# A pair's softmax probabilities: TensorE transposes replaced by 32x32 block transposes on VectorE and a round trip through HBM

## The chip, the core and the metric

The kernel runs on one core of a Trainium2 chip. The metric is device time in microseconds (us) of one execution of the whole program, the median of several. The engines are PE (TensorE, matrix products), DVE (VectorE), ACT (ScalarE) and POOL (GpSimd); SP (SyncE) only issues transfers, which 16 DMA engines carry out. Each engine works through its own instructions in the order of the program, and semaphores tie the engines together.

## What is computed

An audio tower on 64 sequences of 374 frames and 128 channels, in fp32: four rounds of a token mixer, pooling of two frames into one (187 tokens), an attention layer with 8 heads, and a top-1 mixture of 8 experts. The part that the change touches is the attention:

```python
h = _L0_tok_ref(x, ...)                        # mixer, 187 tokens a sequence
input = _layernorm(h)
scores = einsum('bnd,hde,bme->bhnm', input, Q, input)
w = softmax(scores, axis=-1)
weighted = einsum('bhnm,bmd->bhnd', w, input)
out = einsum('bhnd,hdk->bhnk', weighted, V)    # 8 heads of 16
h = h + out.transpose(0, 2, 1, 3).reshape(B, N, H * K)
h = h + _L0_ffn_ref(_layernorm(h), ...)        # 8 experts, one for each token
```

The scores come out with a query in each partition. The product with the values sums over the keys, so it wants the probabilities with a key in each partition: they have to be transposed.

## The kernel before

The kernel has two stages. The first works on pairs of sequences (32 pairs; the two sequences of a pair are "halves", each 187 tokens in a field of 192 columns); the second works on 101 tiles of 128 rows, sorted by expert, and is not touched.

In the first stage an iteration `it` of `step` carries five pairs at once, each one stage further: pair `a = it + 2` in the mixer, `b = it + 1` in pooling, layer norm and queries, `c = it` in the scores and exponentials, `d = it - 1` in the end of its attention and the second layer norm, `e = it - 2` in the choice of the expert. Each iteration has 12 steps (`n` = 0 to 11). Every engine has its own `step` function with the same 12 steps, and the order of the lines in it is the order in which that engine works; nothing is reordered.

A step `n` has one block of scores: two matmuls on PE (`scores_of`, L930), the row maximum on DVE (L734) and two exponentials on ACT (L543) into `prob`. Three steps make a head pair: first half, the remaining 59 rows of both halves, second half. Then PE transposes the probabilities with an identity matrix (`probs_T`, L949 and L950, three transposes of 128x128 a step) into one of two banks of PSUM, and DVE (L729) and ACT (L518, L523) copy them to `pT0` and `pT1` in SBUF. `weighted` (L962, L966) multiplies them with the values, for four heads at a time: `weighted(c, 0)` at step 9 and `weighted(d, 1)` at step 3 of the next iteration. DVE also copies the eight blocks of queries of a pair from PSUM (`qx_copy`, L662).

After `weighted(d, 1)` pair d goes on: copies of the result (L668), transposes of the heads, `merge` (L636 to L645), the layer norm on DVE, `rstd2` on POOL at step 8 (L429, L431, behind the three indirect transfers of L459 at step 7), the normalised rows on DVE at step 9 (L775), and SP stores the rows in `row_store` with five transfers (L323): 128 rows, 64 rows, 5 rows, 59 rows and 128 rows of 1 KB each. The next pair's frames (`xin`, L318) are the only other transfer that SP issues in an iteration. POOL's other work are the squares (L406) and sums (L446) of the mixer.

## Time and profile before

| What | us |
|---|---|
| median of three runs (1638.29 to 1641.49) | 1639.25 |
| the profiled execution | 1635.0 |
| its span, first to last instruction | 1633.3 |
| PE busy in the span | 1567.6 (96%) |
| DVE busy | 985.5 (60%) |
| POOL busy | 895.4 (55%) |
| ACT busy | 857.8 (53%) |

The first stage takes about the first 1145 us of the span, the second the rest. The shares are averages over both. PE counts as busy from a matmul's start to its modelled end, and matmuls overlap, so durations of PE instructions do not add up; the distances of their starts do. What lies between the span and the execution's time (1.7 us) is outside of the program's instructions.

### The profile page before, as it was taken

What the parts mean: (1) busy time and instruction counts of PE and PEld (TensorE: products, weight loads), DVE (VectorE), ACT (ScalarE), POOL (GpSimd) and SP (SyncE); (2) the same over time, 40 slices, a digit from 0 to 9 for tenths busy, and PEclk for the clock granted to TensorE, in tenths of its full rate; (3) what the DMA queues carried; (4) which work ended last, traced back from release to release, by engine and by line L of the source; (5) the groups of instructions that cost most, each with busy time, mean ns of one, the idle gap of its engine ahead of it and who ended that gap; (6) DMA issues with size and microseconds to landing.
All of it is one profiled execution on the core that took longest, in us unless ns stands there. A gap on an engine that the chain in (4) does not pass through costs nothing.

```text
span 1633.3 us, 40824 instructions
## 1 busy us (share of the span) xinstructions
PE 1567.6 (96%) x12077; PEld 1340.0 (82%) x12078; DVE 985.5 (60%) x2782; ACT 857.8 (53%) x2002; POOL 895.4 (55%) x1086
## 2 busy tenths in 40 slices
PE   6999999999999999999999999994699999999997
PEld 2787887877878778887788878883699999999997
DVE  2567777777777777777777777786233333333332
ACT  4566666666666666666666666642223322233331
POOL 6555666656666566665666656633244444444442
PEclk9999999999999999999999999997799999999999
DMA  3001000010010000001000010000455555555541
GB/s 131 11 20 30 20 21 25 23 28 19 19 26 22 28 19 19 25 23 28 19 19 24 23 28 20 11 21 20 138 158 160 159 159 157 157 155 157 156 149 50
DMA packets 75191, 101.21 MB, mean 62 GB/s; under 512 B 27365, under 2 KB 39786, under 8 KB 75008
## 3 DMA queue, kind: packets, MB, share of 16 engines
q1 hardware_dynamic: 63408, 81.78, 17.0%
q0 software_dynamic: 11152, 18.46, 3.7%
q8 instruction: 31, 0.51, 0.2%
q14 instruction: 24, 0.20, 0.1%
q10 hardware_dynamic: 576, 0.27, 0.1%
HBM read 82.24 MB, written 19.68 MB: 62 GB/s over the span
## 4 chain that ended last, share of the span: by engine, by line
PE 93%; DVE 2%; DMA 1%; POOL 1%; issue 1%; ACT 0%; SPq 0%; POOLq 0%; DVEq 0%; ACTq 0%
PE side_ps L869 21%; PE score_ps L930 14%; PE side_ps L899 7%; PE bank L1071 6%; PE score_ps L1071 6%; PE bank L1092 6%; PE bank L1080 6%; PE bank L1096 6%; PE bank L949 5%; PE side_ps L901 3%; PE bank L962 3%; PE bank L950 2%; PE bank L966 2%; PE bank L874 2%; PE side_ps L874 1%; PE side_ps L909 1%
## 5 line engine op out<-in xcount | busy, mean ns | idle before, releaser
L406 POOL TENSOR_TENSOR sq<-xl 128x374 f32<-128x374 f32 x256 | 206.4, 810 | 231.4 <-ACT xl L508 228.2
L543 ACT ACTIVATE prob<-score_ps,neg_max 128x187 f32<-128x187 f32 x756 | 272.5, 414 | 65.5 <-DVE neg_max L734 62.9
L930 PE MATMUL score_ps<-xnT,qx 128*128 128x187 f32 x1512 | 304.5, 324 | 0.0
L734 DVE TENSOR_REDUCE neg_max<-score_ps 128x2 f32<-128x374 f32 x378 | 206.5, 546 | 156.6 <-PE score_ps L930 149.3
L930 PEld LDWEIGHTS score_ps<-xnT,qx 128*128 128x128 f32 x1512 | 245.9, 190 | 38.6 <-issue 0.6
L474 POOL DMA_INDIRECT z<-row_store,tile_ids x101 | 103.6, 1026 | 232.8 <-DVE h_raw L846 215.3
L869 PE MATMUL side_ps<-sq,w_out_c 128*128 128x374 f32 x496 | 206.2, 497 | 5.9 <-POOL sq L406 5.1
L446 POOL TENSOR_TENSOR z_sum<-z_sum,z 128x374 f32<-128x374 f32 x192 | 185.4, 979 | 42.4 <-ACT z L508 41.3
L662 DVE COPY qx<-side_ps 128x384 f32<-128x384 f32 x256 | 142.5, 556 | 106.2 <-PE side_ps L901 95.9
L508 ACT ACTIVATE xl<-side_ps,b_in_sb 128x374 f32<-128x374 f32 x248 | 142.1, 573 | 118.6 <-PE side_ps L869 113.7
L508 ACT ACTIVATE z<-side_ps,b_out_sb 128x374 f32<-128x374 f32 x248 | 142.5, 574 | 96.4 <-PE side_ps L869 93.0
L573 ACT ACTIVATE sq<-bank 128x512 f32<-128x512 f32 x101 | 60.3, 597 | 203.8 <-PE bank L1071 203.8
L869 PE MATMUL side_ps<-xl,w_in_sb 128*128 128x374 f32 x372 | 157.9, 506 | 0.3
L899 PE MATMUL side_ps<-xnT,q_sb 128*128 128x256 f32 x512 | 155.5, 385 | 2.5 <-DVE qx L662 2.3
L833 DVE SCALAR_TENSOR_TENSOR sq<-sq,bank 128x512 f32<-128x512 f32 x101 | 69.5, 688 | 135.8 <-ACT sq L573 135.8
L949 PE MATMUL bank<-ident,prob 128*128 128x128 f32 x768 | 146.7, 273 | 0.8 <-ACT prob L543 0.8
L949 PEld LDWEIGHTS bank<-ident,prob 128*128 128x128 f32 x768 | 104.0, 141 | 39.1 <-issue 20.6
L459 POOL DMA_INDIRECT lists<-ids,place_i x96 | 98.1, 1022 | 59.3 <-issue 36.5
L481 POOL DMA_INDIRECT out_rows<-h_raw,tile_ids x101 | 102.8, 1018 | 44.1 <-issue 33.3
L846 DVE TENSOR_TENSOR h_raw<-z,bank 128x128 f32<-128x128 f32 x101 | 29.1, 288 | 158.0 <-PE bank L1096 158.0
L579 ACT ACTIVATE xl<-bank 128x512 f32<-128x512 f32 x101 | 60.3, 597 | 119.8 <-PE bank L1080 119.8
L899 PEld LDWEIGHTS side_ps<-xnT,q_sb 128*128 128x128 f32 x512 | 89.8, 190 | 37.9 <-DVE qx L662 5.3
(149 smaller groups left out, 3205.8 us busy)
## 6 DMA issues: line engine op xcount, KB each, us to landing
up_w<-in_w SPq DMA_DIRECT2D x202, 256.0 KB
xin<-in_xT SPq DMA_DIRECT2D x32, 374.0 KB, 3.0
row_store<-rows SPq DMA_DIRECT2D x64, 128.0 KB
w_sb<-in_w SPq DMA_DIRECT2D x1, 2048.0 KB, 9.7
row_store<-rows SPq DMA_DIRECT2D x32, 64.0 KB
row_store<-rows SPq DMA_DIRECT2D x32, 59.0 KB
tile_ids<-lists SPq DMA_DIRECT2D x101, 0.5 KB
z<-row_store,tile_ids POOLq DMA_INDIRECT x101, 2.8
```

The source lines that it names most:

```text
L406: gp.tensor_tensor(sq[i][:, h, :], xl[i][:, h, :], xl[i][:, h, :], ALU.mult).then_inc(s["squared"], 1)
L446: gp.tensor_tensor(z_sum[:, h, :], left[:, h, :], right[:, h, :], ALU.add)\
L474: gp.indirect_dma_start(got[n % BANKED][:, :], None, row_store, bass.IndirectOffsetOnAxis(ap=tile_ids[n % LISTED][:, :], axis=0), bounds_c ...
L508: act.activation(dst[:, h, :], mix_bank(a, u)[:, 0:FRAMES], ACT.Tanh, bias=bias[:, i:i + 1])\
L543: e = act.activation(prob[hp % 2][:, row, half * SECOND:half * SECOND + TOK], scores_in(c, n)[:, t, :], ACT.Exp, bias=neg_max[:, n % 4, t: ...
L662: dve.tensor_copy(qx[p][:, j // 2, :, HALF * (j % 2):HALF * (j % 2) + HALF], src).then_inc(s["qx_ok"], 1)
L734: dve.tensor_reduce(neg_max[:, n % 4, :], scores_in(c, n), AX.X, ALU.max, negate=True)\
L869: pe.matmul(mix_bank(a, u)[:, 0:FRAMES], w[:, i, :], rhs[:, h, :], start=True, stop=True)\
L899: pe.matmul(out[:, :, main:main + 128], q_sb[:, j, :], xnT[p][:, :].rearrange("p (t n) -> p t n", t=RT)[:, 0::2, :], start=True, stop=True)
L930: v = pe.matmul(out[:, t, :], q, xnT[p][:, half * SECOND:half * SECOND + TOK], start=True, stop=True)
L949: pe.transpose(dst[:, h, 0:128], p[:, h, first:first + 128], ident[:, :])
L1071: m = pe.matmul(up_ps[2 * i + n % 2][:, c * 128:c * 128 + 128], up_w[slot][:, i, c * 128:c * 128 + 128], xgT[n % 2][:, :], start=True, sto ...
```

## The change

PE no longer transposes probabilities. The 12 steps of a pair are put into another order: four blocks of the first half, four of the remaining rows, four of the second half. The exponentials are written into three tiles of 128 x 1536 (one of each kind). DVE transposes each block of 128 x 384 in blocks of 32x32 (`turn`), one step after its exponentials, into three tiles `turned`. In these a partition holds a key of a block of 32 keys, and the four groups of 32 partitions hold four blocks of queries, so the pieces still have to change partitions. That is done by transfers through a scratch tensor in HBM (`prob_store`): one store of 768 KB for the first half, four stores of 192 KB for the remaining rows, one store of 768 KB for the second half; then for each half six loads of 192 KB, each of 32 keys into 32 partitions. All of them are issued by SP, in chunks of 1 KB (512 bytes in the four stores), with waits on landed stores ahead of the loads.

Both products with the values now lie in the iteration after the scores: `weighted(d, 0)` (first half) at step 1 and `weighted(d, 1)` (second half) at step 5. The copies of queries move from DVE to ACT, which no longer copies probabilities. The mixer has two banks of PSUM in turn. On DVE, PE and POOL the steps of pair d and e move: `rstd2` from POOL's step 8 to 10, the normalised rows from DVE's step 9 to 11, the transposes of them from PE's step 10 to step 0 of the next iteration. Scores have 192 columns for 187 (the five fields between are filled with tokens once more, and their weight in the values is zero). The number of iterations is the same.

The core of the diff:

```diff
@@ SP
+            def main_out(c, kind, p, done):
+                sp.dma_start(prob_store[2 * p + kind // 2, :, 0:128, :].rearrange("k r x -> r k x"),
+                             turned[kind].rearrange("r (k x) -> r k x", k=KB)).then_inc(s[done], 16)
+            def rest_out(c, p):
+                for half in range(2):
+                    cols = slice(half * (ROW // 2), (half + 1) * (ROW // 2))
+                    for j in range(2):
+                        sp.dma_start(prob_store[2 * p + half, :, 128:HALF, 128 * j:128 * j + 128].rearrange("k r x -> r k x"),
+                                     turned[1][64 * j:64 * j + 64, cols].rearrange("r (k x) -> r k x", k=KB))\
+                          .then_inc(s["rest_out"], 16)
+            def probs_in(half, p, done):
+                main, rest = (0, 4) if half == 0 else (2, 0)
+                for tile, at, k, n in ((pT0[:, half], 0, main, 4), (pT1[half], 64 * half, rest, 2)):
+                    for j in range(n):
+                        sp.dma_start(tile[at + 32 * j:at + 32 * j + 32, :, :, :].rearrange("o a h x -> o a (h x)"),
+                                     prob_store[2 * p + half, k + j, :, :].rearrange("(a o) x -> o a x", o=32))\
+                          .then_inc(s[done], 16)
             def step(it, par):
-                a, d = it + 2, it - 1
+                a, c, d = it + 2, it, it - 1
                 nxt = a + 1
+                if runs(d):
+                    wait(sp, s["pv_mm"], d * 2)
+                    wait(sp, s["mainB_out"], d * 16 + 16)
+                    wait(sp, s["rest_out"], d * 64 + 64)
+                    probs_in(1, 1 - par, "pT1_in")
                 if runs(a) and (not isinstance(nxt, int) or nxt < PAIRS):
                     ...
                     sp.dma_start(xin[:, :, :], src.rearrange("p (a n) -> p a n", a=2)).then_inc(s["xin_loaded"], 16)
+                if runs(c):
+                    wait(sp, s["pT0_in"], (c - 1) * 96)
+                    wait(sp, s["pT1_in"], (c - 1) * 96)
+                    wait(sp, s["turned_ok"], c * STEPS + 4)
+                    main_out(c, 0, par, "mainA_out")
+                    wait(sp, s["turned_ok"], c * STEPS + 8)
+                    rest_out(c, par)
+                    wait(sp, s["pv_mm"], d * 2 + 1)
+                    wait(sp, s["mainA_out"], c * 16 + 16)
+                    wait(sp, s["rest_out"], c * 64 + 64)
+                    probs_in(0, par, "pT0_in")
                 if runs(d):
                     wait(sp, s["xn2_ok"], d * RT + RT)
                     for t, lo, hi, at in ((0, 0, 128, 0), (1, 0, 64, 128), (1, 64, SECOND - 128, HALF + TOK),
                                           (1, SECOND - 128, 128, HALF), (2, 0, 128, 256 - SECOND + HALF)):
                         sp.dma_start(row_store[bass.ds(d * COLS + at, hi - lo), :], rows[lo:hi, t, :])\
                           .then_inc(s["rows_stored"], 16)
+                if runs(c):
+                    wait(sp, s["turned_ok"], c * STEPS + 12)
+                    main_out(c, 2, par, "mainB_out")
@@ POOL
-                    if n == 8 and runs(d):
+                    if n == 10 and runs(d):
                         wait_apart(gp, s["mean2"], d * RT + RT, s["filled"])
@@ DVE
+            def turn(q, n):
+                wait(dve, s["exp_ok"], q * STEPS + n + 1)
+                if n % 4 == 0:
+                    sent, dmas = (("mainA_out", 1), ("rest_out", 4), ("mainB_out", 1))[n // 4]
+                    wait(dve, s[sent], q * dmas * 16)
+                dve.transpose(block_view(turned, n), block_view(prob, n)).then_inc(s["turned_ok"], 1)
             ...
                         dve.tensor_reduce(neg_max[:, n % 4, :], scores_in(c, n), AX.X, ALU.max, negate=True)\
                            .then_inc(s["max_ok"], 1)
+                    if n == 0 and runs(d):
+                        turn(d, STEPS - 1)
+                    if n > 0 and runs(c):
+                        turn(c, n - 1)
             ...
+                    if n == 6 and runs(d):
+                        wait(dve, s["pv_mm"], d * 2 + 2)
+                        weighted_copy(0)
+                        weighted_copy(1)
+                    if n == 6 and runs(e):
                         place_rows(e)
             ...
-                    if n == 9 and runs(d):
+                    if n == 11 and runs(d):
                         wait(dve, s["rstd2_ok"], d + 1)
                         for t in range(RT):
                             dve.tensor_scalar(rows[:, t, 0:D], rows[:, t, D:2 * D], mv2[:, t, 0:1],
                                               rstd2[:, t:t + 1], ALU.subtract, ALU.mult).then_inc(s["xn2_ok"], 1)
@@ PE
+            def weighted(q, half, p):
+                ...
+                wait(pe, s["pT0_in" if half == 0 else "pT1_in"], q * 96 + 96)
+                cols = slice(half * HALF, half * HALF + HALF)
+                for g, ps in enumerate((pv_ps, pv2_ps)):
+                    for weights, probs in ((xv[p], pT0[:, half]), (xv_tail[p], pT1[half])):
+                        for j in range(4):
+                            h = 4 * g + j
+                            v = pe.matmul(ps[32 * j:32 * j + VW, cols], weights[:, half, h, :],
+                                          probs[:, :, h % 2 * 4 + h // 2, :], ...)
             ...
+                    if n == 0 and runs(e):
+                        wait(pe, s["xn2_ok"], e * RT + RT)
+                        three_transposes(lambda t: d_ps[:, t * 128:t * 128 + 128],
+                                         lambda t: rows[:, t, 0:D], s["xn2_tr"])
+                    if n == 1 and runs(d):
+                        weighted(d, 0, 1 - par)
             ...
-                    if n == 3 and runs(d):
+                    if n == 5 and runs(d):
                         weighted(d, 1, 1 - par)
             ...
-                    if m == 2 and runs(c):
-                        main_T(c, hp, 0)
-                    if m == 1 and runs(q):
-                        tails_T(q, two)
```

## Rows read from the trace of the kernel before

**Rows 1.** Busy us (instructions) of each engine by stretch; granted clock, DMA share, GB/s.

```profile
600.00:700.00 100.00, 99.98 (x735) 80.39 (x734) 74.39 (x225) 65.50 (x156) 63.19 (x80) 1.00 0.09 23
...
1200.00:1300.00 100.00, 100.00 (x899) 100.00 (x898) 36.32 (x65) 29.98 (x66) 45.26 (x45) 1.00 0.53 158
```

**Rows 2.** The chain of waits over one pair, 534.7 to 568.7 us, by line.

```profile
by line: PE side_ps L869 32.7%; PE score_ps L930 23.2%; PE side_ps L899 10.2%; PE bank L949 7.7%; PE side_ps L901 5.2%; PE bank L962 4.6%; PE bank L950 3.9%; PE bank L966 3.8%; PE bank L874 2.9%; PE side_ps L909 2.0%; PE side_ps L874 1.9%; 
```

**Rows 3.** Timeline of PE: start us, length us, what; the second weighted product's start.

```profile
91.86 0.53 PE L962 MATMUL bank<-pT,xv 128*32 128x192 f32 x8
...
568.72 0.53 PE L962 MATMUL bank<-pT,xv 128*32 128x192 f32 x8
...
1075.34 0.53 PE L962 MATMUL bank<-pT,xv 128*32 128x192 f32 x8
...
1101.47 0.53 PE L962 MATMUL bank<-pT,xv 128*32 128x192 f32 x8
...
1118.22 0.53 PE L962 MATMUL bank<-pT,xv 128*32 128x192 f32 x8 [0.60 <-ACT pT L523]
```

**Rows 4.** Groups by line, 400 to 800 us: busy us, mean ns.

```profile
L729 DVE COPY pT<-bank 128x384 f32<-128x384 f32 x47 | 26.0, 553 | 0.0
...
L662 DVE COPY qx<-side_ps 128x384 f32<-128x384 f32 x96 | 53.4, 556 | 35.1 <-PE side_ps L901 31.0 <-issue 1.6
...
L523 ACT ACTIVATE pT<-bank 128x384 f32<-128x384 f32 x47 | 23.0, 489 | 0.0
```

**Rows 5.** The chain in order of time: start us, us to the next.

```profile
544.47 0.64 PE score_ps L930 x4
...
545.10 0.22 PE bank L949 x2
...
545.32 0.11 PE bank L950
```

**Rows 6.** Timeline of DVE: the normalised rows in the loop, and near its end.

```profile
585.73 2.67 DVE L775 TENSOR_SCALAR rows<-rows,mv,rstd 128x128 f32<-128x128 f32 x3
...
1112.55 0.86 DVE L775 TENSOR_SCALAR rows<-rows,mv,rstd 128x128 f32<-128x128 f32 x3 [1.23 <-POOL rstd L431]
```

**Rows 7.** Timeline of POOL over half a pair in the loop.

```profile
580.70 1.12 POOL L459 DMA_INDIRECT lists<-ids,place_i  x1 [0.64 <-issue]
...
584.75 0.89 POOL L431 TENSOR_TENSOR rstd<-ve,minus_half 128x3 f32<-128x3 f32 x1
...
585.62 1.92 POOL L446 TENSOR_TENSOR z_sum<-z_sum,z 128x374 f32<-128x374 f32 x2
...
587.51 1.57 POOL L406 TENSOR_TENSOR sq<-xl 128x374 f32<-128x374 f32 x2
```

**Rows 8.** Timeline of SP: transfers issued, start us, us, how many.

```profile
520.56 3.10 SPq L323 DMA_DIRECT2D row_store<-rows  x5
...
531.25 0.38 SPq L318 DMA_DIRECT2D xin<-in_xT  x1
...
554.53 3.30 SPq L323 DMA_DIRECT2D row_store<-rows  x5
```

**Rows 9.** DMA rates in 40 slices: 554 to 562, then 521 to 523 us.

```profile
GB/s 0 0 0 0 0 0 36 323 287 10 0 174 164 16 0 15 20 20 20 0 15 82 276 169 82 77 36 26 26 26 20 26 20 0 0 0 0 0 0 0
...
GB/s 0 0 0 0 0 0 0 20 164 348 348 348 348 348 348 185 144 21 0 0 0 0 0 0 0 143 184 205 164 205 266 41 124 41 21 21 0 0 0 0
```

**Rows 10.** DMA view: 526 to 527.2 us; a load's median us to landing.

```profile
DMA packets 30, 0.03 MB, mean 24 GB/s; under 512 B 2, under 2 KB 30, under 8 KB 30
...
xin<-in_xT SPq DMA_DIRECT2D x1, 374.0 KB, 3.1
```

**Rows 11.** Busy us by stretch, 2 us each; columns as in Rows 1.

```profile
34.00:36.00 2.00, 0.45 (x2) 0.00 (x0) 0.79 (x2) 0.57 (x1) 1.92 (x4) 1.00 0.00 2
...
38.00:40.00 2.00, 2.00 (x5) 0.81 (x4) 0.00 (x0) 0.95 (x2) 1.19 (x2) 0.51 0.00 0
...
40.00:42.00 2.00, 1.45 (x5) 0.98 (x4) 0.51 (x1) 0.57 (x1) 1.07 (x2) 0.63 0.00 0
```

More of the change, by code:

```diff
@@ L54 @@
 SECOND = 2 * 192 - TOK
+KB = HALF // 32
+PADS = HALF - TOK
 HD = 16
@@ L924, in scores_of @@
                 for t in range(2):
-                    half = t if m == 1 else m // 2
-                    if m == 1:
+                    half = t if kind == 1 else kind // 2
+                    if kind == 1:
                         q = qx[p][:, hp, half, 128:256]
@@ L993, in step @@
                     hp, m = divmod(n, 3)
-                    q, two = (d, 3) if hp == 0 else (c, hp - 1)
                     if m == 0 and runs(a):
```

261 lines of the change are left out of this document (114 added, 147 removed).

## The prediction

> **What bounds the kernel now.** I read first the busy time by stretches. In the loop of the first stage PE is busy 99.98 of 100 us at the full clock (2.4 GHz), DVE 74, ACT 66, POOL 63, and the DMA engines are almost free (0.09); in the second stage, which the change leaves alone, PE is also full [rows 1]. Then the chain of waits over one pair: all that it names is PE, and the share that can be removed is there, 7.7% and 3.9% for the transposes of L949 and L950 [rows 2]. The starts of the second weighted product give the period: 568.72 - 91.86 = 476.9 us for 14 pairs, 34.1 us; from the first pair (91.86) to the thirtieth (1075.34) it is 983.5 us, 33.9 a pair, since the mixer ends earlier [rows 3]. So the first stage is 32 periods of a full PE, and what PE loses in work is won, unless something else now takes longer than PE.
>
> **What leaves PE.** 36 transposes a pair at 0.11 us from start to start [rows 5] are 3.96 us, which is 11.6% of 34 [rows 2]. Added: 24 score matmuls with 5 more columns; 0.64 us carry 2 x 187 columns [rows 5], so 24 x 5 x 1.7 ns = 0.2 us. The weighted products keep their 32 matmuls. PE's own floor is 34.0 - 3.96 + 0.2 = 30.3 us a pair.
>
> **DVE and ACT.** DVE loses 4 copies of probabilities and 8 of queries, 12 x 0.555 = 6.7 us [rows 4], and gains 12 transposes of the same 128x384. The trace has no such transpose. Bounds are 0.29 and 0.89 us for a third of it, the 128x128 fp32 work from SBUF to SBUF of L775 without and with POOL beside it, 0.86 and 2.67 us for 384 columns [rows 6]; the copies of 384 columns, 0.555 us, lie between [rows 4], have the same shape and one source, and I take them. Then DVE stays at 25.4 us a pair (74.4% of 34.1) plus some 0.4 for the two extra additions in pooling: under PE's floor. The Trainium skill (Vector Engine (DVE) Microarchitecture Reference, "3.8 The reshape front-end and per-opcode configuration") says that the transposing front end sustains one element per cycle per lane; no run here shows it, and the sum by it would be the same. ACT loses 8 copies of 0.489 us [rows 4] and gains 8 of queries: even.
>
> **The new path.** The second half's probabilities have to go through HBM between step 11 of one iteration and step 5 of the next. I take t = 0 at the start of `weighted(d, 1)` and follow the pair until the next one can start.
>
> (1) To the end of the normalised rows: now 588.40 - 568.72 = 19.7 us, over six steps (step 3 to 9) [rows 3, 6]. In the new order it is six steps again (5 to 11). PE is 2 us quicker over these, but POOL's `rstd2` now stands behind two pairs of sums and one of squares: the place of the experts known at about 6.2 (two scores, two copies of the result and five small operations on DVE), three indirect transfers 584.75 - 580.70 = 4 us, 1.92 + 1.57 + 1.92, then 1.2 [rows 7]: 17 us, and 2.67 for the rows themselves beside POOL's next sums, 19.7. Without that neighbour they take 0.86 [rows 6], so 18.0 to 19.7; I take 19.7, as in the loop.
>
> (2) SP issues in the order of its program. The store of the second half (`main_out(c, 2)`) stands behind the five stores of the normalised rows. DVE's last transpose of pair c is done about 1 us after these rows, but SP needs 3.1 to 3.3 us to issue the five [rows 8], beginning 0.2 us after the rows' end. And one of them, 59 rows, moves on a single DMA engine: behind the burst the rate falls to 20 to 26 GB/s [rows 9], 24 GB/s in the window of its end [rows 10], and the last packet comes at 560.6, 6.1 us after the first issue, or 527.2, 6.6 after it [rows 8 to 10]. I take 6.4.
>
> (3) The store's 768 packets of 1 KB are 48 for each engine. On the engine that is late they queue behind: 48 x 1 KB at 24 GB/s = 2.1 us, and 0.4 for the landing (0.2 to 1.0, a part of the 2.0 below). The 15 others are done earlier and don't count. The store lands at 19.7 + 0.2 + 6.4 + 2.1 + 0.4 = 28.8.
>
> (4) SP then issues six loads, 1.18 MB. A load of 374 KB takes 3.1 us from issue to landing [rows 10]; at the best rate of a store, 348 GB/s, its bytes take 1.1, so 2.0 us are fixed. At 348 GB/s the six would take 2.0 + 3.4 = 5.4. But each load reaches only 32 partitions. The nearest row is the store of 64 partitions, which follows the one of 128 in the same view: 164 to 205 GB/s against 348 with the engines just as busy [rows 9]. At 195 it is 2.0 + 6.1 = 8.1. I take 7.6, near the slow end, since that row has the same fault in kind. Issue (six at 0.38 to 0.66 [rows 8]) is hidden under this. The Trainium skill (SBUF — State Buffer, "Door 1: The DMA port swizzle (why `[64,N]` ≈ `[32,N]`)") speaks against the change here: 32 partitions in a row reach 8 of the 16 ports, as 64 do, and it gives 189 GB/s for such a transfer. The trace's 64-partition store agrees (164 to 205); by the page's figure the term would be an estimated 8.2, without the rule 5.4.
>
> The period by this path is 28.8 + 0.1 + 7.6 = 36.5 us. PE's path beside it: PE waits in step 0 for the normalised rows (19.7), and from their transposes to `weighted(d, 1)` has 11.3 us of work (7 mixer matmuls of 0.63, 5 scores of 0.65, values 0.66, the first weighted product 1.4, gate and the rest 1.5), so it arrives at 31.0. The trip has 11.3 us of cover and takes 16.8; PE stands still for 5.5 us in every pair.
>
> The other trip (remaining rows out, first half in) starts after DVE's transpose at about 8.3: four stores of 64 partitions, 786 KB at 195 GB/s, 4.0 + 2.0, then loads 7.6, is 22; `weighted(d, 0)` comes to PE at 22. It fits barely, and what it lacks falls into the wait at step 5 anyway. `xin` is issued behind the loads and needed an iteration later: no cost. DMA work is 4.7 MB a pair, about 20 of 36 us at these rates; it is the order, not the bandwidth, that costs.
>
> **The sum.** 29 periods of 36.5 are 1058.5 against 983.5: +75. The last two gaps have no mixer: the rows are ready 1113.41 - 1101.47 = 11.9 after the product [rows 3, 6], so 11.9 + 16.8 = 28.7 each, against 26.1 and 16.8 now [rows 3]: +14.5. Start and drain I leave equal. The profiled execution took 1635.0 us (0.3% under the median 1639.25; span 1633.3): 1635 + 90 = 1725. The sum turns from gain to loss at a period of 33.4. Its ends: 18.0 + 0.2 + 6.1 + 2.1 + 0.2 + 0.1 + 5.4 = 32.1 (1598) and 19.7 + 0.2 + 6.6 + 2.1 + 1.0 + 0.1 + 8.1 = 37.8 (1763).
>
> **Rivals.**
> The trip is hidden. The place is step 5; it decides where the trip from the normalised rows to the landed loads is under 11.3 us. The period is then 31.0, 29 x -2.9 = -84, the last gaps 23.2 each, +3.5: 1555, faster. For it: DMA engines idle nine tenths of the loop. Against it: the trip is two transfers one after the other with 2.0 us fixed each, and even without the late engine (issue 3.3 + 0.4, 2.3 of bytes) and with full-rate loads it is about 13 (1600). Chance for all of 1550 to 1630: 0.18.
>
> The clock falls as well. After a stretch with PE busy 0.45 of 2 us the granted clock is 0.51 and 0.63 in two later ones [rows 11], that is partly at 1.2 GHz; those cost 2 x 0.49 + 2 x 0.37 = 1.7 us of PE's time. A stall of 5.5 us in each pair could do the same, just on the path from the weighted product to the next rows: up to 1.7 x 29 = 49 us more, 1775. For it: the same length of idling. Against it: PE idles for shorter pieces in the beginning with the clock full. Chance 0.18.
>
> VectorE's transposes are slow. It decides from 0.55 + (36.5 - 25.8) / 12 = 1.4 us each; at L775's rate beside POOL (2.67) DVE has 51 us a pair and the kernel takes over 2100. Against it: one source, as a copy. Chance 0.05.
>
> **Chances.** The round trip as summed, 1640 to 1770: 0.55; clock 0.18; transposes 0.05; hidden or nearly 0.18; a period so near 33.4 that nothing is seen, 0.04. A measurement of this kernel can tell about 0.2% (3 us) from no change. Faster 0.18, same 0.04, slower 0.78. The range of 1600 to 1800 leaves out most of the hidden case and the far end of the clock and of the transposes, a tenth on each side.
>
> **What would show it.** Right: starts of `weighted(d, 1)` 35 to 38 us apart; PE idle 4 to 7 us ahead of it, released by a DMA; SP's store of the second half issued some 3 us after the rows; the loads of 32 partitions at half the rate of the stores of 128; DVE's transposes near 0.5 us. Wrong: PE busy all through with a period near 31 (hidden); DVE busy all through (transposes); PE idle mostly ahead of step 1 (the other trip); a granted clock below 1.00 in the loop says the second rival.

## The result, and the profile after

The changed kernel takes 1924.53 us (median of 4, 1920.30 to 1929.99) against 1638.77 for the kernel before on the same chips: a ratio of 1.1744, interval 1.1703 to 1.1786. The forecast was 1725 us, 1600 to 1800. The sign was right; the size was not, and the range missed it.

The page of the changed kernel: PE's busy time; the chain that ended last, by engine and by line; and the group of the weighted products.

```profile
PE 1581.3 (82%) x10925; PEld 1287.5 (67%) x10926; DVE 1068.4 (55%) x2846; ACT 841.4 (44%) x2002; POOL 886.1 (46%) x1086
...
PE 42%; DMA 36%; SPq 13%; issue 4%; DVE 3%; POOL 1%; ACT 1%; POOLq 0%; ACTq 0%; DVEq 0%
DMA prob_store<-turned 26%; DMA pT<-prob_store 9%; SPq L336 7%; PE bank L1100 5%; PE score_ps L1100 5%; PE bank L1109 5%; PE bank L1121 5%; PE bank L1125 5%; PE score_ps L984 4%; PE bank L1001 4%; PE side_ps L923 3%; SPq L369 3%; SPq L327 3%; PE side_ps L953 2%; PE bank L923 2%
...
L1001 PE MATMUL bank<-pT,xv 128*32 128x192 f32 x1024 | 88.6, 421 | 201.8 <-DMA pT<-prob_store 201.8
```

Where [rows 2] named only PE, half of the chain is now transfers (36%) and their issue on SP (13%). The largest piece is not the loads (`pT<-prob_store`, 9%) but the stores (`prob_store<-turned`, 26%). In the loop the stretch that answers to [rows 1] has PE at 83 of 100 us and a granted clock of 0.90:

```profile
600.00:700.00 100.00, 83.40 (x514) 62.49 (x514) 64.73 (x180) 51.37 (x126) 49.02 (x63) 0.90 0.61 123
```

The starts of the second weighted product [rows 3] give the bookkeeping of the profiled execution, span 1928.2 us: first pair 94.7, then 29 periods of 42.42 us, two last gaps of 44.7 and 44.2, and 514.5 behind them. My sum had 91.9, 29 of 36.5, two of 28.7, and 515.1. Of the 205 us between them, 172 are the period and 31 the last two gaps. So the question is what makes a period 5.9 us longer than summed. SP's timeline of one pair (start us, us, what) begins 8.9 us after the weighted product at 475.7:

```profile
484.58 2.89 SPq L327 DMA_DIRECT2D prob_store<-turned  x4
497.38 2.75 SPq L336 DMA_DIRECT2D pT<-prob_store  x6
500.43 2.60 SPq L369 DMA_DIRECT2D row_store<-rows  x5
503.13 0.40 SPq L319 DMA_DIRECT2D prob_store<-turned  x1
509.56 2.76 SPq L336 DMA_DIRECT2D pT<-prob_store  x6
512.69 0.36 SPq L353 DMA_DIRECT2D xin<-in_xT  x1
```

The four stores of the remaining rows are issued at 484.58, and SP can issue the loads that wait for them only at 497.38: 12.8 us here, 12.3 in the median, where my sum had 6.0. Until then SP stands in that wait, and behind it, in program order, lie six loads (2.75 us of issue), the stores of the normalised rows and the store of the second half. The rows were ready at 497.2; their stores begin 3.3 us later. Then the second half's store takes 6.4 us (503.13 to 509.56), and its loads 8.1 in the median, both near the sum. The longest pieces of the chain of waits over the next pair (product at 518.41) say the same; the normalised rows of my step 1 are not on it:

```profile
529.33 10.39 DMA prob_store<-turned
545.62 6.54 DMA prob_store<-turned
554.58 5.32 DMA pT<-prob_store
```

A second thing shows on DVE, which I had not looked for. These are two groups by line (busy us, mean ns), then the two additions of one pair on DVE's timeline:

```profile
L726 DVE STREAM_TRANSPOSE turned<-work 128x384 f32<-128x384 f32 x384 | 218.4, 569 | 3.9
...
L704 DVE TENSOR_TENSOR rows<-h_res,attn 128x192 f32<-128x192 f32 x64 | 128.3, 2004 | 4.5
```

```profile
485.19 0.36 DVE L704 TENSOR_TENSOR rows<-h_res,attn 128x192 f32<-128x192 f32 x1
...
487.99 4.07 DVE L704 TENSOR_TENSOR rows<-h_res,attn 128x192 f32<-128x192 f32 x1
```

The new transpose takes 0.569 us, as summed (0.555). But one of the two equal additions of the merge takes 4.07 us instead of 0.36. It starts inside a run of six operations on POOL (sums and squares) and ends at 492.06, just behind the run's end at 491.82 (POOL's timeline):

```profile
482.84 1.11 POOL L508 DMA_INDIRECT lists<-ids,place_i  x1 [1.21 <-DVE place_i L775]
484.26 0.97 POOL L508 DMA_INDIRECT lists<-ids,place_i  x1 [0.30 <-issue]
485.54 0.97 POOL L508 DMA_INDIRECT lists<-ids,place_i  x1 [0.31 <-issue]
486.52 1.93 POOL L495 TENSOR_TENSOR z_sum<-z_sum,z 128x374 f32<-128x374 f32 x2
488.39 1.58 POOL L455 TENSOR_TENSOR sq<-xl 128x374 f32<-128x374 f32 x2
489.92 1.90 POOL L495 TENSOR_TENSOR z_sum<-z_sum,z 128x374 f32<-128x374 f32 x2
```

The third thing is where PE waits, and its clock. PE's timeline has the longer wait (in brackets) ahead of the first weighted product, not the second:

```profile
504.97 0.87 PE L1001 MATMUL bank<-pT,xv 128*32 128x192 f32 x8 [5.24 <-DMA pT<-prob_store]
...
518.41 0.53 PE L1001 MATMUL bank<-pT,xv 128*32 128x192 f32 x8 [0.65 <-DMA pT<-prob_store]
```

Both trips are late at once. The first half's in this pair: 8.9 + 12.8 + 7.6 for its loads is 29.3, and after the first product PE works for 12.8 us, the first 6 of them at a lower clock (below), so it is ready for the second at 42.1. The second half's loads release it at 42.7, 0.65 us later. The stall ahead of the first product is followed by a lower clock, the third column from the end of each stretch (1.00 is 2.4 GHz, 0.50 is 1.2 GHz).

```profile
475.70:478.70 3.00, 2.99 (x41) 2.41 (x42) 0.92 (x2) 1.07 (x3) 0.83 (x1) 1.00 0.68 241
502.70:505.70 3.00, 0.73 (x12) 0.49 (x16) 0.00 (x0) 0.00 (x0) 0.00 (x0) 0.71 1.10 292
505.70:508.70 3.00, 3.00 (x30) 1.63 (x23) 0.00 (x0) 0.00 (x0) 0.00 (x0) 0.50 0.46 160
508.70:511.70 3.00, 3.00 (x13) 2.40 (x13) 1.05 (x2) 0.86 (x2) 0.00 (x0) 0.65 0.37 107
```

### The profile page after: what moved, and what is told of

It is laid out like the page before. It is cut to its first block, busy times and chain, and to the rows that moved or that the text cites. A ratio compares the mean times of both kernels' runs of the same rounds, so it can differ in the third digit from the quotient of the medians.

```text
span 1928.2 us, 38838 instructions
## 1 busy us (share of the span) xinstructions
PE 1581.3 (82%) x10925; PEld 1287.5 (67%) x10926; DVE 1068.4 (55%) x2846; ACT 841.4 (44%) x2002; POOL 886.1 (46%) x1086
## 4 chain that ended last, share of the span: by engine, by line
PE 42%; DMA 36%; SPq 13%; issue 4%; DVE 3%; POOL 1%; ACT 1%; POOLq 0%; ACTq 0%; DVEq 0%
DMA prob_store<-turned 26%; DMA pT<-prob_store 9%; SPq L336 7%; PE bank L1100 5%; PE score_ps L1100 5%; PE bank L1109 5%; PE bank L1121 5%; PE bank L1125 5%; PE score_ps L984 4%; PE bank L1001 4%; PE side_ps L923 3%; SPq L369 3%; SPq L327 3%; PE side_ps L953 2%; PE bank L923 2%
## 5 line engine op out<-in xcount | busy, mean ns | idle before, releaser
L794 DVE TENSOR_REDUCE neg_max<-score_ps 128x2 f32<-128x384 f32 x378 | 208.0, 550 | 397.8 <-PE score_ps L984 397.6
L591 ACT ACTIVATE work<-score_ps,neg_max 128x192 f32<-128x192 f32 x756 | 277.2, 423 | 168.3 <-DVE neg_max L794 148.3
L984 PE MATMUL score_ps<-xnT,qx 128*128 128x192 f32 x1512 | 331.0, 344 | 3.5 <-ACT work L591 3.3
L1001 PE MATMUL bank<-pT,xv 128*32 128x192 f32 x1024 | 88.6, 421 | 201.8 <-DMA pT<-prob_store 201.8
L726 DVE STREAM_TRANSPOSE turned<-work 128x384 f32<-128x384 f32 x384 | 218.4, 569 | 3.9
L1001 PEld LDWEIGHTS bank<-pT,xv 128*32 128x32 f32 x1024 | 35.8, 131 | 217.4 <-issue 108.9
L563 ACT ACTIVATE qx<-side_ps 128x384 f32<-128x384 f32 x256 | 126.9, 496 | 105.7 <-PE side_ps L955 105.3
L557 ACT ACTIVATE z<-side_ps,b_out_sb 128x374 f32<-128x374 f32 x128 | 73.8, 577 | 203.6 <-PE side_ps L923 203.3
L704 DVE TENSOR_TENSOR rows<-h_res,attn 128x192 f32<-128x192 f32 x64 | 128.3, 2004 | 4.5
L923 PE MATMUL side_ps<-sq,w_out_c 128*128 128x374 f32 x256 | 118.8, 549 | 7.7 <-POOL sq L455 7.7
```

What stands on the lines that cost most here:

```text
L591: e = act.activation(dst, scores_in(c, n)[:, t, :].rearrange("p (k x) -> p k x", k=KB), ACT.Exp, bias=neg_max[:, n % 4, t:t + 1])
L704: dve.tensor_tensor(rows[:, :, D + 64 * g:D + 64 * g + 64], h_res[p][:, :, 64 * g:64 * g + 64], attn[:, :, :].rearrange("p (t h) v -> p t ...
L726: dve.transpose(block_view(turned, n), block_view(prob, n)).then_inc(s["turned_ok"], 1)
L794: dve.tensor_reduce(neg_max[:, n % 4, :], scores_in(c, n), AX.X, ALU.max, negate=True)\
L923: pe.matmul(mix_bank(u)[:, 0:FRAMES], w[:, i, :], rhs[:, h, :], start=True, stop=True)\
L984: v = pe.matmul(out[:, t, :], q, xnT[p][:, half * HALF:half * HALF + HALF], start=True, stop=True)
```

## The experiments

All ratios are to the kernel before, run beside on the same chip. That kernel took 1634.5 to 1648.5 us on the chips of the runs (e1 to e4, e5 to e8, e9 to e12, e13 to e15, and e16 with e17 each shared a chip), so runs of different groups are compared by their ratios, not by their times. The period is from the first pair's second weighted product to the thirtieth's, over 29, in the profiled execution. The diffs are shortened: `...`, or words in place of code, stand for what is left out.

| run | what | us | ratio, 95% interval | period |
|---|---|---|---|---|
| after | the change | 1924.5 | 1.1744, 1.1703 to 1.1786 | 42.4 |
| e1 | remaining rows stored in 1-KB rows | 1921.8 | 1.1750, 1.1711 to 1.1788 | 42.0 |
| e2 | each such store into HBM of its own | 1926.1 | 1.1753, 1.1722 to 1.1784 | 42.4 |
| e3 | second half's store ahead of the rows' | 1860.7 | 1.1346, 1.1323 to 1.1369 | 40.3 |
| e4 | loads wait for no store | 1757.6 | 1.0736, 1.0702 to 1.0771 | 37.2 |
| e5 | scattered writes write nothing | 1844.8, one run | only the first stage compares | 40.3 |
| e6 | scattered writes late | 2073.1 | 1.2631, 1.2607 to 1.2655 | 47.7 |
| e7 | addition with one SBUF source | 1924.1 | 1.1730, 1.1709 to 1.1750 | 42.2 |
| e8 | e6 and e7 | 2070.6 | 1.2647, 1.2607 to 1.2688 | 47.1 |
| e9 | scattered writes early | 1819.6 | 1.1043, 1.1008 to 1.1078 | 38.6 |
| e10 | e9 and e7 | 1819.7 | 1.1034, 1.1000 to 1.1069 | 38.9 |
| e11 | e10 and e3 | 1742.3 | 1.0573, 1.0540 to 1.0606 | 36.0 |
| e12 | e11, remaining rows loaded apart | 1689.6 | 1.0238, 1.0201 to 1.0274 | 34.8 |
| e13 | e10, 20 more matmuls in the stall | 1761.1 | 1.0780, 1.0762 to 1.0798 | 36.9 |
| e14 | e10, loads over 128 and 64 partitions | 1791.4 | 1.0968, 1.0948 to 1.0988 | 37.9 |
| e15 | e12, its loads behind the stores | 1645.3 | 1.0065, 1.0043 to 1.0086 | 33.2 |
| e16 | e15, the writes kept in their place | 1645.6 | 1.0038, 1.0025 to 1.0051 | 33.6 |
| e17 | e16, the rows a step earlier | 1626.2 | 0.9919, 0.9900 to 0.9939 | 32.8 |

**The form of the slow stores.** My first theory blamed the 512-byte pieces.

```diff
-sp.dma_start(prob_store[2 * p + half, :, 128:HALF, 128 * j:128 * j + 128]...   # both stores write halves of one row
+e1: sp.dma_start(prob_store[2 * p + half, 3 * j:3 * j + 3, 128:HALF, :]...     # 1-KB rows
+e2: sp.dma_start(prob_store[2 * p + half, :, 128 + 32 * j:160 + 32 * j, :]...  # 512 bytes, a stretch each
```

> The four stores of the remaining rows write 1-KB rows of HBM, each row by one DMA (three of the six key blocks by one store, three by the other), instead of both writing 512-byte halves of the same rows; the bytes, the 64 partitions and the issues stay, and the order of the data in HBM is no longer that of the loads, so the weighted products see permuted probabilities. Theory A: these stores land 12.2 us after their first issue instead of the 6.0 of my sum because many of their 512-byte packets take 0.3 to 4.9 us, and SP, which stands in the wait for them, sets the period of 42.4 us. Then they land in 6 to 7 us, SP is free for the rows' stores at their end, and the period is 22.5 (rows) + 3.0 (their issue) + 6.4 + 8.0 = 39.5 to 40: 29 x -2.5 = -73, 1835 to 1860 us. Theory B (64 partitions reach only half the ports, and that is why they are slow): nothing moves, 1920 to 1930.

> The four stores of the remaining rows keep their 512-byte pieces, but each writes a stretch of HBM of its own, so that no row of 1 KB is written in halves by two DMAs at the same time; data permuted as in the run with 1-KB rows. If the size of the piece makes the slow packets, the stores still take about 12 us, the period stays 42 to 43 us and the time 1915 to 1930. If two DMAs that write into one KB at the same time make them, the stores land in 6 to 7 us and the time is that of the run with 1-KB rows, 1835 to 1860.

The landing stays at 12.3 and 12.4 us and the time does not move: neither the size of the pieces nor their neighbourhood in HBM is the cause. That first theory fell. Its rival, the 64 partitions, fits these two runs; the runs on the scattered writes decide against it.

**The order on SP.**

```diff
 if runs(c):
+    wait(sp, s["turned_ok"], c * STEPS + 12); main_out(c, 2, par, "mainB_out")
 if runs(d):
     (five stores of the normalised rows)
-if runs(c):
-    wait(sp, s["turned_ok"], c * STEPS + 12); main_out(c, 2, par, "mainB_out")
```

> The store of the second half goes out ahead of the five stores of the normalised rows; all else as in the changed kernel. Theory A with the order on SP: the store is issued 2.8 us earlier and no longer stands behind the single late DMA engine, so it lands 4.5 us after its issue, as the store of the first half does, instead of 6.4. Period 42.6 - 2.8 - 1.9 = 37.9, with part of it lost if the rows or PE's own work come later: 37.9 to 39.8, 1790 to 1850 us. Rival: the period is set by something else (DVE's late rows, PE at the lower clock), and under 1 us a pair comes back: over 1895 us.

2.1 us a pair come back, where 2.8 to 4.7 were expected. The store is issued at 24.1 instead of 27.6, but takes 6.5 us and not 4.5, and the loads behind it take 9.6 instead of 8.1. The first half's loads, issued at 21.3 us after the product, are still moving beside the store, and the stores of the rows now lie ahead of the second half's loads. In e11, where the first half's loads go out at 15.8, the same store takes 4.4 and the loads 9.9.

```diff
-    wait(sp, s["mainB_out"], d * 16 + 16); wait(sp, s["rest_out"], d * 64 + 64)
     probs_in(1, 1 - par, "pT1_in")     # the same for the first half
-    prob_store[2 * p + half, k + j, :, :]
+    xT[32 * j:32 * j + 32, 3072 * half:3072 * half + 3072], every other KB
```

> Each load of probabilities reads the same number of bytes in the same pieces from the kernel's input instead of the stored probabilities and so waits for no store: the stores remain, the round trip is gone as a wait (the weighted products work on other numbers). It tells how much of the 290 us is the trip and how much the new order of the work. Theory A: the period falls to PE's own path, 31 us by my sum, or up to 34 with DVE's late rows: 1555 to 1650. Rival: PE's path from the weighted product to the next rows is longer than I summed (merge behind POOL, lower clock), the period stays over 36 and the time over 1710.

The rival's numbers came: the period is 37.2, not 31. Its reason is one half of the cause. The chain over one pair goes from the product to DVE's merge (the late addition above, 4.15 us there), to the normalised rows, which end at 21.5, and from them to SP, not to PE. SP issues the second half's loads behind the rows' stores all the same (25.3 us after the product), and they take 11.7 us behind that traffic. Being free of a wait did not free the loads of the queue they stand in.

**The scattered writes.** In every run so far, the stores of the remaining rows and POOL's three indirect transfers (of 128 indices each, 4 bytes an index, into the experts' lists) go out together, in the pair above at 484.6 and at 482.8 to 486.5. In the kernel before the indirect transfers met no large transfer [rows 3, 7, 8].

```diff
-e5: ap=place_i[:, t:t + 1]
+e5: ap=no_rows[:, t:t + 1]      # every index past the bound
-e6: if n == 7 and runs(e):
+e6: if n == 11 and runs(e):     # the block of the three transfers
```

> POOL's three indirect transfers a pair get indices that all lie past the bound, so they write nothing into the experts' lists (the second stage then has no rows to gather, and only the first stage, by the starts of the second weighted product, is to be compared). In the trace of the changed kernel and of the runs with 1-KB rows and with stores apart, the slow packets begin when these transfers and the four stores of the remaining rows go out together (both start 7 to 12 us after the weighted product), and the two big stores, which lie elsewhere, have none. Theory C: the slow packets come from the scattered 4-byte writes. Then the four stores land in about 6 instead of 12 us, SP is free at the rows' end, and the period falls from 42.4 to 39 to 40 us. Rival D: the four stores are slow by themselves (64 partitions, four DMAs together): they still take about 12 us and the period stays at 42 to 43.

> POOL issues the three scattered writes at the end of its iteration, some 22 us after the weighted product, instead of ahead of its sums; the rest as in the changed kernel. Theory C: the stores of the remaining rows land 6 us earlier, and POOL's sums no longer run as one block beside DVE's merge, so the 4.07 us of the addition at L704 fall too; slow packets may now show in the loads or the rows' stores. Period 36.5 to 40, 1740 to 1850 us. Rival D: the stores stay at 12 us and the time within 15 us of 1924.

DMA rates in 40 slices, of the changed kernel from 444 to 456 us, then of e5 from 424.9 to 431:

```profile
GB/s 0 123 186 171 138 248 297 148 147 80 15 29 20 19 27 75 104 127 120 21 17 39 70 29 60 34 0 17 10 29 29 26 17 75 72 7 0 0 0 0
```

```profile
GB/s 2 2 0 0 0 0 0 0 0 131 185 188 178 185 144 128 175 255 326 299 272 160 197 212 208 178 168 154 215 245 302 299 245 114 3 0 0 0 0 0
```

The same bytes, by the same four stores: in the one the rate falls after 3 us and then stays at 75 GB/s or less but for one hump (104 to 127); in the other it is 114 or more from the first full slice to the last. SP's timeline of e5, and then of e6:

```profile
424.92 2.99 SPq L327 DMA_DIRECT2D prob_store<-turned  x4
430.47 2.74 SPq L336 DMA_DIRECT2D pT<-prob_store  x6
437.85 2.72 SPq L369 DMA_DIRECT2D row_store<-rows  x5
```

```profile
533.26 2.83 SPq L327 DMA_DIRECT2D prob_store<-turned  x4
538.59 2.75 SPq L336 DMA_DIRECT2D pT<-prob_store  x6
543.70 2.60 SPq L369 DMA_DIRECT2D row_store<-rows  x5
546.42 0.40 SPq L319 DMA_DIRECT2D prob_store<-turned  x1
560.96 2.76 SPq L336 DMA_DIRECT2D pT<-prob_store  x6
```

Without the writes the stores land in 5.6 us (424.92 to 430.47); the period, 40.3, is just above the 39 to 40 expected. POOL still issues the three transfers there, so their issue alone does not slow the stores. With the writes moved to the end of the iteration these stores land in 5.3 us, and the second half's store, which the writes now meet, takes 14.5 (546.42 to 560.96) instead of the 6.4 of the changed kernel. The slow packets follow the writes. Counted from the packet records, over 20 pairs of the loop (packets over 0.3 us, their time summed, between which times after the weighted product nine tenths of them begin):

```
kernel   packets a pair   us summed   10% to 90% begin   first indirect transfer at
before        13.9            6.1         24.2 - 32.1        12.0
after         87.7           95.6         12.6 - 24.6         7.2
e1            85.4          105.2         12.3 - 24.5         7.2
e5            12.6            5.8         17.2 - 36.3         9.1 (writes nothing)
e6            81.0          100.6         25.9 - 39.3        22.2
e9            11.2            5.0         17.1 - 34.2         0.4
e12           90.5          108.2          5.7 - 32.6         2.0
```

That settles the largest cause. e6 as a version was a loss, and my expectation of it wrong: I had named the collision that it walks into and priced it at nothing.

**DVE's addition.**

```diff
-dve.tensor_tensor(attn[:, :, :], tr[:, :, 0:HD], (1 / sum), ALU.mult)
+dve.tensor_tensor(tr[:, :, 0:HD], tr[:, :, 0:HD], (1 / sum), ALU.mult)    # tr lies in PSUM
 dve.tensor_tensor(rows[...], h_res[p][...],
-                  attn[...], ALU.add)
+                  tr[:, :, 0:HD], ALU.add)
```

> The merged heads are multiplied in place in PSUM, so DVE's addition at L704 has one SBUF source beside one in PSUM; the rest as in the changed kernel. Theory: the addition with two SBUF sources waits for a run of POOL's sums (4.07 us in the trace of the changed kernel where the first of the two takes 0.36); with one source it takes 0.4 and the rows are ready 3.7 us earlier. Alone this gives little, since SP stands behind the slow stores and their loads until 25.6 us after the weighted product, later than the rows anyway: 1 us a pair or less, 1890 to 1925. Rival: the rows do set the period, 3 us a pair and more: under 1840.

> Both together: the scattered writes late and the addition with one SBUF source. If these two are what my sum did not have, the period comes to the sum's own 36.5 us (rows at about 18 to 19.7, their issue and the store 9.1, loads 7.6): 1710 to 1760 us, more than the two gains alone added up. Rival: a third cause (TensorE at the lower clock after each stall, the loads' own time) keeps the period over 38: over 1780.

The addition by itself (instructions that write `rows`; min, median, max in ns) in e7:

```profile
L704 DVE TENSOR_TENSOR rows<-h_res,bank x64: 353/354/355, 103.1 to 1413.3; 128x192 f32<-128x192 f32 x64
```

So it was the second SBUF source: 64 of 64 take 0.35 us. The Trainium skill (SBUF — State Buffer, "🔬 SBUF: two separate sides") says that DVE and GpSimd share one port pair as an exclusive lock, and that a DVE operation with two SBUF inputs takes part in it against a GpSimd operation that reads SBUF. The two rows agree: 4.07 us in POOL's run, 0.354 with one input in PSUM. Yet it is worth nothing alone, as expected: the rows end at 20.2 instead of 21.5 us (1.3 us earlier, not the 3.7 expected), and SP comes to their stores at 24.4 (24.8 in the changed kernel). e8 was expected at 1710 to 1760 us and lies with e6, since the second half's store takes some 15 us there as well.

**The writes where nothing else moves.**

```diff
+if n == 5 and runs(e - 1):
+    scatter_rows(e - 1, 1 - par)     # a pair later; place_i and ids twice
 if n == 7 and runs(e):
     (ids)
-    for t in range(RT): gp.indirect_dma_start(lists, ...)
```

> POOL issues the three scattered writes of a pair one iteration later, right after the sums of its step 5 (0 to 5 us after the weighted product), where the changed kernel's DMA engines move nothing; the indices and places are doubled for it. The two runs before say that the slow packets go where the scattered writes go (none without them, in the rows' and the second half's stores with them late). Theory C: the stores of the remaining rows land in 5.6 us, no other transfer has slow packets, and POOL's sums start 3 us earlier. Period 37 to 40.3 (40.3 without the writes at all), 1765 to 1860 us. Rival: the first store's end or POOL's squares now meet the writes and it stays over 41: over 1885.

> The early scattered writes and the addition with one SBUF source together. If my sum lacked only the slow packets and DVE's wait for POOL, the period is near its 36.5 us: 36 to 38.5, 1715 to 1790. If TensorE's lower clock behind each stall costs 2 to 3 us a pair on this path too (0.50 to 0.71 for some 6 us in the runs before), it stays at the upper end or above: 38 to 40, 1770 to 1835.

By the ratios 7.0% of the time before, some 115 us, come back in e9, within what was expected. The stores land in 5.4 us. With POOL's sums spread out, the addition of two SBUF sources has a median of 0.359 us there, so e10 adds nothing. e10's 38.9 is outside the 36 to 38.5 expected if the sum lacked nothing but these two, and inside the 38 to 40 expected if the low clock costs as well.

**The clock.**

```diff
+for _ in range(20):
+    pe.matmul(pv_ps[:, HALF:HALF + 128], ident[:, :], ident[:, :], start=True, stop=True)
 weighted(d, 1, 1 - par)
```

> The version with early scattered writes and one SBUF source, and 20 more matmuls of the identity with itself (128 columns, about 0.21 us each, 4.3 us in all) ahead of the second weighted product, into PSUM columns that this product then writes anew. They fall into the 4.7 us in which PE waits for the loads and add nothing to the path if that wait stays. If the lower clock behind the stall costs the 2 to 3 us (granted clock 0.50 to 0.82 for 6 us after the wait), it stays at 1.00 and the period goes from 38.9 to 36 to 37 us, 1740 to 1775 us against 1820. If the clock is not the cause, nothing moves (1810 to 1825) or the matmuls cost their time (up to 1940).

Two stretches of 3 us from the weighted product on, of e10, then of e13:

```profile
446.80:449.80 3.00, 2.98 (x33) 1.86 (x34) 0.00 (x0) 0.00 (x0) 1.34 (x2) 0.50 0.80 274
449.80:452.80 3.00, 3.00 (x13) 2.19 (x13) 0.76 (x2) 1.08 (x3) 0.75 (x1) 0.82 0.00 0
```

```profile
429.80:432.80 3.00, 3.00 (x42) 2.22 (x42) 0.00 (x0) 0.31 (x1) 0.97 (x1) 1.00 0.67 229
432.80:435.80 3.00, 3.00 (x17) 2.30 (x17) 2.60 (x10) 2.21 (x6) 1.99 (x4) 1.00 0.00 0
```

Work that computes nothing makes the kernel faster: the clock stays at 1.00 (2.4 GHz), the ratio falls from 1.1034 to 1.0780 (some 42 us, 1.4 a pair), and the period of the profiled executions by 2.0 us. The steps within a pair give 1.9: after the product the remaining rows' stores start at 10.7 us in e10 and 8.9 in e13, and the rows end at 21.6 and 19.7. Now SP's timeline keeps within 0.6 us of my sum at each step (weighted product at 429.8):

```profile
438.70 2.79 SPq L328 DMA_DIRECT2D prob_store<-turned  x4
444.08 2.75 SPq L337 DMA_DIRECT2D pT<-prob_store  x6
449.75 2.60 SPq L370 DMA_DIRECT2D row_store<-rows  x5
452.47 0.40 SPq L320 DMA_DIRECT2D prob_store<-turned  x1
458.43 2.76 SPq L337 DMA_DIRECT2D pT<-prob_store  x6
```

**The loads' 32 partitions.**

```diff
-for j in range(n): tile[at + 32 * j:at + 32 * j + 32, ...] <- prob_store[..., k + j, :, :]     # six of 32 partitions
+for j in range(3): tile[at:at + n, 2 * j:2 * j + 2, ...] <- prob_store[..., 2 * j:2 * j + 2, rows_in, :]
```

> The version with early scattered writes and one SBUF source, with the six loads of a half over 128 or 64 partitions (two key blocks each) instead of 32; the bytes, pieces of 1 KB and issues stay, the probabilities arrive permuted. If the 32 partitions cost what my sum took (7.6 against 5.4 us at the rate of the 128-partition store), a pair gains 2 us at the end and the first half's trip too: period 36.5 to 37.2, 1750 to 1770 us, and the loads take 5 to 6 us from the first issue. If the 1-KB pieces or the six issues set their time, they stay at 7.5 to 8 us and the time at 1810 to 1825.

The loads take 7.6 instead of 8.0 us, where I expected 5 to 6; the period falls by 1.0 in the profiled executions, and by the ratios the gain is 0.7% (some 11 us, 0.4 a pair). So going from 32 partitions to 128 and 64 is worth about a fifth of what my sum gave it; a third of the bytes still goes to 64 partitions. The load of the next mixer input (issued 3.7 us behind the first of them in e14) and the next pair's first store (4.4 us) share the engines with their end. But the first half's loads, which have neither beside them, gain little more: from first issue to landing 6.8 instead of 7.4 us in the median.

**All of it together.**

```diff
+rest_in(0, ...); rest_in(1, ...)   # e12: remaining rows in a store of their own, two loads a half
 # e12 also: e9, e7, e3, and the 59-row store as 48 and 11 rows
-e15: probs_in(0, ...) ahead of rest_out(c, par)
+e15: probs_in(0, ...) behind rest_out(c, par)
+e16: wait_apart(gp, s["pv_mm"], e * 2 + 6)       # ahead of the scattered writes
-e17: rstd2 at n == 10, normalised rows at n == 11
+e17: rstd2 at n == 9, normalised rows at n == 10
```

> As the run before, and the store of the second half ahead of the five stores of the rows. By my sum the trip loses SP's 3.1 us of issue and the late engine's tail, 16.8 to some 12.5 (store 4.5, loads 7.8), against 11.3 us of cover: period 31.5 to 34.5, 1585 to 1670 us, since the first half's trip (22 by my sum) then is as late as the second's. Rival: the first half's trip and the clock hold it at 35 and more: over 1685.

> A version to beat both kernels: early scattered writes, the addition with one SBUF source, the second half's store first, the 59-row store in two (48 and 11 rows), and the trip split: the remaining rows go to a store of their own, so that the loads of the main rows (four of six blocks of queries) wait for the main store alone and the remaining rows of both halves are loaded as soon as they land. The trip at the end of a pair is then one store of 768 KB and loads of 768 KB instead of 1.15 MB: 4.5 + 5.5 = 10, under the 11.3 us of cover. If the mechanism is the round trip with these four faults alone, PE sets the pace: period 30.5 to 33, 1545 to 1630 us. If it stays over 34, something else that I have not named holds it.

> The combined version again, with the first half's loads of main rows issued behind the stores of the remaining rows instead of ahead of them, so that nothing but the end of the first store moves while the scattered writes go out. In the run before, these stores took 11 to 13 us again and the slow packets were in the loads and stores that met the writes. Expected: the stores land in 5.5 us, the first half is in at 20 us, no stall: period 31 to 33.5, 1560 to 1645 us. Rival: ten loads behind each other on SP hold the second half's store, and it stays at 34 to 36 us, 1650 to 1720.

> The combined, reordered version, and POOL waits with the scattered writes of a pair until the second weighted product of the pair two later is done, so that they keep their place in the last pairs too. The loop stays at 33.2 us. In the last pairs a load and a store that took 13.2 and 13.6 us take some 5: 16 us less, 1625 to 1633 us, a ratio of 0.993 to 0.999. If the last pairs are slow for another reason: 1640 to 1648.

> As the run before, with POOL's two small operations for the second layer norm ahead of its sums of step 9 instead of behind them, and the normalised rows one step earlier on DVE. PE waits 1.0 us a pair for these rows in the loop of the run before last; without it the period is 32.2 to 32.7 us: 1600 to 1620. If DVE's rows only meet POOL's sums elsewhere, nothing moves.

e11's store lands in 4.4 us as expected, but the loads take 9.9 behind the rows' stores, and the period is 36.0, not 31.5 to 34.5. From e12 on several changes go in together, so these runs price none of them. e12, at 34.8 instead of 30.5 to 33, walked into the writes again, since its first loads had been put where they are (see the table of packets: many start 3 to 9 us after the product, when these loads move and the remaining rows' stores are not out, so loads are slowed too). e15 takes most of that away (some 32 slow packets a pair, 18 us summed), its period is 33.2 as expected, and PE waits for no DMA in the loop (400 to 800 us). The first part of e16's expectation held, the last two gaps fell from 40.5 and 35.5 to 33.5 and 30.6 us, but the loop's period in the profiled execution rose from 33.2 to 33.6, and instead of the 16 us expected the ratio moved by less than its interval. In e16 the writes begin 0.3 us later, and the slow packets rise to some 49 a pair (33 us summed); whether that is why the loop lost was not tried. e17 is faster than the kernel before by 0.8% (13 us), which is more than its interval; the 1600 to 1620 us expected were not reached. Its waits on PE, 400 to 800 us (total, times, longest), have almost no DMA left:

```profile
PE side_ps L944 <- POOL sq L468: 6.2, 12, 0.5
PE side_ps L974 <- ACT qx L584: 4.5, 11, 0.4
PE bank L1022 <- DMA pT<-prob_store: 1.7, 3, 0.7
```

## Why the prediction was wrong

Its steps, as medians over 22 pairs of the loop, us after the weighted product:

```
                                          predicted   after   e13
remaining rows' stores issued                8.3        8.9     8.9
 ... landed after                            6.0       12.3     5.4
normalised rows end                         19.7       21.5    19.7
their stores issued                         19.9       24.8    19.9
second half's store issued                  23.0       27.6    22.7
 ... landed, loads issued                   28.8       34.0    28.7
next weighted product                       36.5       42.5    36.9
```

**Right.** DVE's transposes (0.569 us), the order of SP and the late store behind the rows' stores in steps 2 and 3 (landed at 28.7 in e13 against 28.8 summed; 6.0 us behind the rows' stores, 4.4 ahead of them in e11), and that the way through HBM, not PE, sets the period. The end of the rows at 19.7 agrees in e13 to the tenth by luck: my step 1 has the three indirect transfers ahead of POOL's sums, and e13 has not; e7, which has them, comes to 20.2. Of the signs that I had named, SP's store of the second half came late, but 6.1 us after the rows and not 3, and two that were to speak against the sum came as well: PE idle mostly ahead of step 1, 5.24 us against 0.65 to 1.07 at the second product, and a clock below 1.00 in the loop (0.90).

**The step that failed** is the paragraph on the other trip: "four stores of 64 partitions, 786 KB at 195 GB/s, 4.0 + 2.0 [...] It fits barely, and what it lacks falls into the wait at step 5 anyway." Two things are wrong in it. The 6.0 us were taken from a stretch without other small writes; I had the scattered writes in the same argument, in step 1 ("three indirect transfers 584.75 - 580.70 = 4 us"), as time on POOL only, and never asked what they are beside when they land. They took the stores to 12.3 us (5.4 in e9, where they are moved away). And the sentence on what is lacking looked at PE alone: SP stands in that wait, and the rows' stores and the second half's store are behind it. 8.9 + 12.3 + 3 of issue is 24.2 (24.8 measured), later than the 19.9 at which my step 2 let SP begin. The second half's store is late by 4.6 us from there on, most of the 5.9; and the first half's loads, 7.6 us behind the same wait, hold PE's own path as long. By the runs, moving the writes gives 3.8 us a pair (42.4 to 38.6).

**The clock** was a rival with a chance of 0.18, at 1.7 us a pair on top of the sum. It is no rival but a part of the case: the stall and the low clock came together, and holding the clock is worth 1.4 to 2.0 us a pair once the writes are moved (e10 to e13). In the changed kernel itself it costs less. The remaining rows' stores start 8.87 us after the product in the 17 of 29 pairs in which the clock up to there is 1.00, and at 10.2 to 11.5 in the 12 others, where it is 0.69 to 0.84: 0.7 us a pair in the mean. My argument against it, shorter idling earlier in the kernel with a full clock, did not bear on a stall in every pair.

**The loads' term** was right in size (8.1 against 7.6) and mostly wrong in reason: I took it from the ports, and e14 gives these only 0.4 to 0.6 us of it. No six loads of a half came near the low end that I built on the full rate, 5.4.

**The last two gaps** were 44.7 and 44.2 instead of 28.7 each. I had put only the rows and the second half's trip into them. The remaining rows' stores, issued 9.7 and 9.2 us after the product beside the writes, take 15.0 us each there, and SP stands in that wait as in the loop. Moving the writes early in the loop left these gaps at 40 to 42 us (e9, e10); pacing them in e16 took 12 us from the two. That all of the 31 us are this was not shown.

**The rival of the hidden trip** fell for this kernel: with the waits gone altogether (e4) the period is still 37.2. In e17, with the writes, the order and the split of the loads changed, the trip is all but hidden, and the gain is 13 us and not 84: the mean period is 32.8, not the 31.0 of PE's path.

**The sum redone.** With the writes and the clock out of the way the period is 36.92 (e13) against the 36.5 summed. What is left is the loads, 8.1 and not 7.6. The last gaps (40.7 and 38.7) stay 22 us over the sum together. The range failed because every term had its bounds and the pairs of terms had none: no bound was for two transfers that meet.

## What to carry to other kernels

When a change puts transfers where the DMA engines were idle, list what else issues DMAs in that stretch, the small indirect ones first, and read off when they land; take a price from an undisturbed stretch as a lower bound. Follow each wait on a queue that issues in order to everything behind it on that queue, also when the wait itself seems to fit. Cost a stall of PE with the clock that follows it, not as a rival to it.

## What the runs showed of the hardware that I had not expected

Three indirect transfers of 512 bytes each slow what the DMA engines move beside them: 80 to 90 packets a pair, most of 512 bytes or 1 KB, take 0.3 to 6 us each (95.6 us summed a pair, against 5.0 in e9, where the writes meet no store of the remaining rows), stores and loads alike. The size and place of the stores' pieces made no difference (e1, e2). Why, whether the memory or the engines' queues, was not tried.

Twenty matmuls without a purpose, 4.7 us of PE's time in the pair shown, bought 1.4 to 2.0 us in every pair by holding the clock.
